# Graph network, second layer: rows of x W selected by a slot-to-node matrix instead of windows loaded from memory and a permutation

**Profile.** How to read it: one execution, slowest core, us unless ns; L and a number is a source line. 1 busy time by engine, 2 the same in 40 slices (tenths; PEclk the granted TensorE clock), 3 DMA queues, 4 the chain that set the end, 5 groups by cost and what they waited for, 6 DMA issues and landing times.

```text
span 2443.5 us, 65559 instructions
## 1 busy us (share of the span) xinstructions
PE 2093.5 (86%) x16726; PEld 1891.1 (77%) x16726; DVE 1570.7 (64%) x4270; ACT 927.7 (38%) x2581; POOL 1273.3 (52%) x1307
## 2 busy tenths in 40 slices
PE   7699878888787788763699999999999998998894
PEld 7587666666666666642699999999999998888894
DVE  6488766666666666677455555555555555898897
ACT  3444333333333333332255555555555552000003
POOL 6777777777777777758244444444444442000000
PEclk9799999999999999985799999999999999999997
DMA  5577766666666666641355555555555555888885
GB/s 144 159 204 207 199 183 181 183 181 183 181 182 183 180 182 181 181 127 45 116 174 172 173 170 171 173 171 173 171 170 173 171 172 183 255 249 250 250 255 160
DMA packets 533166, 441.02 MB, mean 180 GB/s; under 512 B 63527, under 2 KB 498179, under 8 KB 533036
## 3 DMA queue, kind: packets, MB, share of 16 engines
q1 hardware_dynamic: 445072, 252.92, 37.4%
q0 software_dynamic: 53312, 138.17, 18.6%
q10 hardware_dynamic: 34652, 48.67, 6.8%
HBM read 294.01 MB, written 145.49 MB: 180 GB/s over the span
## 4 chain that ended last, share of the span: by engine, by line
PE 52%; POOL 30%; issue 11%; DMA 2%; DVE 2%; ACT 1%; DVEq 1%; SPq 0%; ACTq 0%; POOLq 0%
POOL whole L384 26%; PE z_ps L1314 12%; PE t_ps L1314 11%; PE m_ps L1293 7%; PE z_ps L1341 5%; PE s_ps L1302 4%; PE m_ps L1341 4%; PE t_ps L1341 3%; POOL whole L390 2%; DMA whole<-q_tab,src_ti 1%; PE m_ps L1223 1%; POOL m L373 1%; PE m_ps L1224 1%; DVEq L1058 1%; ACT whole L723 1%
## 5 line engine op out<-in xcount | busy, mean ns | idle before, releaser
L384 POOL DMA_INDIRECT whole<-q_tab,src_ti x784 | 752.8, 960 | 239.0 <-issue 234.7
L406 POOL DMA_INDIRECT tab<-whole,row_at x392 | 396.8, 1012 | 478.2 <-ACT whole L677 360.5
L1022 DVE TENSOR_SCALAR whole<-iota_n,late 128x384 f32<-128x384 f32 x784 | 292.8, 435 | 410.1 <-PE z_ps L1314 208.0
L1223 PE MATMUL m_ps<-ident,whole 128*128 128x128 f32 x1568 | 323.0, 288 | 172.7 <-DMA whole<-q_tab,src_ti 156.0
L1223 PEld LDWEIGHTS m_ps<-ident,whole 128*128 128x128 f32 x1568 | 241.6, 194 | 209.2 <-DMA whole<-q_tab,src_ti 128.6
L1224 PE MATMUL m_ps<-oh,win 128*128 128x128 f32 x1568 | 308.3, 279 | 0.0
L1047 DVE SCALAR_TENSOR_TENSOR whole<-iota_f,scratch,whole 128x384 f32<-128x384 f32 x440 | 272.4, 619 | 48.1 <-PE m_ps L1341 34.7
L610 ACT ACTIVATE m<-m_ps,bias 128x512 f32<-128x512 f32 x196 | 134.7, 687 | 423.7 <-PE m_ps L1224 410.7
L1314 PE MATMUL z_ps<-whole 128*128 128x129 f32 x2352 | 290.9, 281 | 0.0
L1314 PE MATMUL t_ps<-whole 128*128 128x129 f32 x2352 | 288.6, 279 | 0.0
L1314 PEld LDWEIGHTS z_ps<-whole 128*128 128x128 f32 x2352 | 272.2, 193 | 1.5
(11 more groups left out here) (248 smaller groups left out, 3184.8 us busy)
## 6 DMA issues: line engine op xcount, KB each, us to landing
win<-p_tab SPq DMA_DIRECT2D x784, 64.0 KB
seg_tab<-run_e SPq DMA_DIRECT2D x196, 256.0 KB
win<-xw_tab SPq DMA_DIRECT2D x784, 64.0 KB
whole<-tab ACTq DMA_DIRECT2D x220, 200.0 KB
whole<-tab SPq DMA_DIRECT2D x220, 200.0 KB
row_bc<-seg_row_tab SPq DMA_DIRECT2D x196, 128.0 KB
whole<-q_tab,src_ti POOLq DMA_INDIRECT x784
row_bc<-seg_row_tab SPq DMA_DIRECT2D x196, 64.0 KB
```

The costliest lines, as they stand in the source:

```text
L384: pool.indirect_dma_start(qg[:, g % RING, j, :], None, q_tab[:, :], IOA(ap=src_ti[:, t:t + 1], axis=0)).then_inc(q_ld[g % RING], 16)
L406: pool.indirect_dma_start(tab[:, :], IOA(ap=row_at[0:FR, k:k + 1], axis=0), fat[0:FR, k % RR, :], None).then_inc(fat_st[k % RR], 16)
L1022: last = V.tensor_scalar(perm[:, s, j, :], iota_n[:, 0:SLOTS], slot_t[:, ds(GT * grp(i, r) + j, 1)], None, ALU.is_equal)
L1223: mm(m1_ps[:, s, c], lhsT=qg[:, r % RING, j, :], rhs=ident[:], start=True, stop=False)
```

**Old kernel.**

| what | before |
|---|---|
| median of three runs | 2446.42 us (2445.53 to 2447.05) |
| profiled execution, its own time | 2445.3 us |
| its span | 2443.5 us |
| PE, PEld, DVE busy in the span | 2093.5 (86%), 1891.1 (77%), 1570.7 us (64%) |
| ACT, POOL busy in the span | 927.7 (38%), 1273.3 us (52%) |
| part one of the second layer, 1198 to 2049 us: PE, DVE, ACT, POOL busy of 851 us | 848.06, 430.21, 465.69, 396.84 us |
| the same, granted clock and DMA share | 0.99, 0.55 |
| part two, 2049 to 2415 us: PE, DVE busy of 366 us | 326.05, 324.10 us |
| the same, granted clock and DMA share | 0.99, 0.83 |

**Computes.**

```python
edge_index = jnp.stack([src, dst])                     # 100000 edges, sorted by dst; 6250 nodes of 128 values
# first layer, for every edge: two matmuls and relu, then the maximum over the edges of each dst
x = layernorm(x + L0(x, edge_index, ...))
# second layer: gathers the rows of node dst, adds them up at node src
dst2, src2 = edge_index[0], edge_index[1]              # the names are swapped: dst2 is src, src2 is dst
msgs = edge_weight[:, None] * x[src2]
AX = segment_sum(msgs, dst2, num_segments=6250)
x = layernorm(x + AX @ W.T + b)
```

**Change tried.** x W is computed for windows of 123 consecutive compacted nodes (`WN`, 51 windows), each with 128 rows, and stays in SBUF (`xw_cols`); the five rows left of each window carry, in two extra columns, what is added with the weight (three bf16 parts) and the key (two parts). A pair is now a chunk of 256 edges and a window: 391 + 51 - 1 = 441 of them (`NF`). VectorE builds two bf16 one-hots for each tile (`marks`): slot of the edge (384 wide) and node of the edge in the window (123 wide); ScalarE puts the five values beside the second (`meta_copy`). TensorE multiplies the two over the two tiles (`select`), ScalarE evicts the resulting 128x384 matrix as fp32 (`sel_copy`), and with it TensorE takes rows out of the window in SBUF (`fetched`), three products of 130 columns. The weight is multiplied in at the eviction, two slots on VectorE (`fat_rows`) and one on ScalarE (`fat_copy`). The loads of `xw_tab` and of its row numbers in the second layer, and its store, are gone. Part two has 490 pairs, seven loads in flight instead of ten, and seven banks instead of five. Rows of `tab` keep 400 words. Registers for the window and the chunk are loaded once for 21 pairs. What is set up once is longer. The diff, cut to its core:

```diff
-KW = D + 1
+KW = D + 2
 RW = 400
-NF = K
-NPAIR = NF + NBK - 1
-PU = 20
-PL = 10
-PS = 5
-RR = 8
+META = 5
+WN = P - META
+NW = -(-(N + 1) // WN)
+KU = -(-E // (CK * P))
+XW = D + 2
+NF = KU + NW - 1
+MU = 21
+MT = NF // MU
+MS = 3
+IB = 7
+AHEAD = 2 * IB
+NPAIR = NF + NBK
+PU = 35
+PL = 7
+PS = 7
+RR = 7
...
-        xw_tab = dram("xw_tab", [HX * P, D])
...
-        xw = whole[:, 3 * HX * D:4 * HX * D].rearrange("p (h d) -> p h d", d=D)
+        xw_cols = whole[:, 3 * HX * D:3 * HX * D + NW * XW]
+        xw = xw_cols.rearrange("p (w d) -> p w d", d=XW)
...
+        meta = sb("meta", [P, META, T], BF)
+        cid_t = key_t
+        win_off = w_t[:, 0:NF]
+        code = sb("code", [P, SLOTS], BF)
+        meta_rows = sb("meta_rows", [P, XW])
...
+                if g == 6:
+                    pool.wait_ge(tr_out, 3)
...
-            for k in range(K):
-                if k % GK == 0:
-                    pool.wait_ge(at_ev, k // GK + 1)
+            for k in range(NF):
+                if k % IB == 0:
+                    pool.wait_ge(at_ev, k // IB + 1)
...
-            sp.wait_ge(run_done, G)
-            for r in range(UN):
-                rows1(0, r)
-            for b in range(HX // GT):
-                sp.wait_ge((xw_even, xw_odd)[b % 2], b // 2 + 1)
-                sp.dma_start(xw_tab.rearrange("(h p) d -> p h d", p=P)[:, b * GT:(b + 1) * GT, :], xw[:, b * GT:(b + 1) * GT, :]).then_inc(xw_st, 16)
-            sp.wait_ge(xw_st, 16 * (HX // GT))
-            for r in range(UN):
-                windows(xw_tab, 0, r, UN)
-            with sp.Fori(1, IT) as i:
-                for r in range(UN):
-                    sp.wait_ge(mt_ps, grp(i, r - UN) + 1)
-                    sp.sem_inc(sp_waited, 1)
-                    rows1(i, r)
-                    windows(xw_tab, i, r, UN)
             for s in range(RR):
-                sp.wait_ge(fat_st[s], 16 * (K // RR))
+                sp.wait_ge(fat_st[s], 16 * (NF // RR))
...
+            act.wait_ge(m1_done, G)
+            nc.scalar.activation(xw[96:P, :, :], meta_rows[96:P, :].unsqueeze(1).to_broadcast([P - 96, NW, XW]), ACT.Copy).then_inc(meta_set, 1)
...
-                nc.scalar.activation(xw[:, b * GT:(b + 1) * GT, :], by_block(place_ps[b % len(place_ps)]), ACT.Copy).then_inc(xw_even, 1)
-            def message_ev(i, r):
...
+                n = len(wins(b))
+                nc.scalar.activation(xw[0:WN, b * GT:b * GT + n, 0:D], by_block(place_ps[b % len(place_ps)])[0:WN, 0:n, :], ACT.Copy).then_inc(xw_even, 1)
+            def meta_copy(i, r, at):
+                s = r % MS
+                if old(i, r - MS, MU):
+                    act.wait_ge(sel_ps, grp(i, r - MS, MU) + 1)
+                nc.scalar.activation(win_hot[:, s, :, WN:P], meta[:, :, ds(at, CK)].rearrange("p m j -> p j m"), ACT.Copy).then_inc(meta_ev, 1)
+            def sel_copy(i, r):
+                s = r % MS
+                act.wait_ge(sel_ps, grp(i, r, MU) + 1)
+                if old(i, r - MS, MU):
+                    act.wait_ge(fat_ps, grp(i, r - MS, MU) + 1)
+                nc.scalar.activation(sel[:, s, :], sel_bank[s], ACT.Copy).then_inc(sel_ev, 1)
+            def key_copy(i, r):
+                act.wait_ge(fat_part, grp(i, r, MU) + 1)
+                nc.scalar.activation(fat[:, r % RR, 0:SL * KW].rearrange("p (q w) -> p q w", w=KW)[:, :, D:KW],
+                                     fat_bank[r % MS][:, :, D:KW], ACT.Copy).then_inc(key_ev, 1)
             def fat_copy(i, r):
-                for c in range(GK):
...
+                q = SL - 1
+                act.wait_ge(key_ev, grp(i, r, MU) + 1)
+                nc.scalar.activation(fat[:, r % RR, q * KW:q * KW + D], fat_bank[r % MS][:, q, 0:D], ACT.Copy,
+                                     scale=fat[:, r % RR, q * KW + D:q * KW + D + 1]).then_inc(fat_ev, 1)
+            def row_at_ev(i, b):
+                n = MU // IB * i + b
+                act.wait_ge(at_ps, n + 1)
+                nc.scalar.activation(row_at[:, ds(IB * n, IB)], at_bank, ACT.Identity, bias=iota_p[:, :]).then_inc(at_ev, 1)
+            def step1(i, r, at):
+                if at:
+                    meta_copy(i, r, at[r])
+                if live(i, r - 3):
+                    key_copy(i, r - 3)
+                if live(i, r - 1):
+                    sel_copy(i, r - 1)
+                if live(i, r - 3):
+                    fat_copy(i, r - 3)
+                if r % IB == IB - 1 and live(i, r + AHEAD):
+                    row_at_ev(i, (r + AHEAD) // IB)
+            def turn1(i):
+                _, at = nc.values_load_multi_w_load_instructions(
+                    two_at[0:1, ds(MU * i, MU)], engines=bass.OrderedEngineSet([mybir.EngineType.Activation]), min_val=0, max_val=T - CK,
...
+                for r in range(MU):
+                    step1(i, r, at)
             act.wait_ge(fat_zero, 1)
...
+            row_at_ev(0, 0)
+            row_at_ev(0, 1)
+            turn1(0)
...
+            link(V.tensor_copy(meta[:, 0, :], w_t))
+            link(V.tensor_tensor(w_t, w_t, meta[:, 0, :], ALU.subtract))
+            link(V.tensor_copy(meta[:, 1, :], w_t))
+            link(V.tensor_tensor(w_t, w_t, meta[:, 1, :], ALU.subtract))
+            V.tensor_copy(meta[:, 2, :], w_t)
+            V.tensor_copy(meta[:, 3, :], blk_t[:])
+            link(V.scalar_tensor_tensor(meta[:, 4, :], blk_t[:], float(-P), key_t[:], ALU.mult, ALU.add))
+            by_tile(2, [cid_t[:, :]])
+            link(V.tensor_scalar(bound, iota_n[0:PA, 0:NW], float(WN), float(WN), ALU.mult, ALU.add))
+            link(V.tensor_tensor(base_less, base_f[:, :].rearrange("p (k c) -> p k c", c=CK)[:, :, 0].unsqueeze(1).to_broadcast([PA, NW, 4]),
+                                 bound.unsqueeze(2).to_broadcast([PA, NW, 4]), ALU.is_lt))
+            V.tensor_reduce(base_count, base_less, axis=AX_X, op=ALU.add).then_inc(base_counted, 1)
+            dve.wait_ge(win_counted, 1)
...
+            link(V.tensor_scalar(run[:, 0, 0:SLOTS], iota_n[:, 0:SLOTS], 2.0, -256.0, ALU.mult, ALU.add))
+            V.tensor_tensor(code[:], run[:, 0, 0:SLOTS], iota_n[:, 0:SLOTS], ALU.max)
...
-            V.tensor_scalar(lots[:], many[:], ROUND, ROUND, ALU.add, ALU.subtract).then_inc(lots_done, 1)
-            dve.wait_ge(lots_done, 1)
+            V.tensor_scalar(lots[:, 0:K], many[:], ROUND, ROUND, ALU.add, ALU.subtract).then_inc(lots_done, 1)
+            dve.wait_ge(lots_T_ps, 1)
+            V.tensor_copy(lots_T, lots_T_bank).then_inc(lots_T_sb, 1)
+            dve.wait_ge(lots_ps, 1)
+            V.tensor_copy(lots[:], lots_bank).then_inc(lots_sb, 1)
+            dve.wait_ge(lots_sb, 1)
...
+            link(V.tensor_scalar(third_t[:], slot_t[:], 2.0, -256.0, ALU.mult, ALU.add))
+            V.tensor_tensor(slot_t[:], slot_t[:], third_t[:], ALU.max)
...
-            V.tensor_copy(step[:], step_bank).then_inc(step_done, 1)
+            link(V.tensor_scalar(lots[:], step_bank, 1.0 / 256.0, ROUND, ALU.mult, ALU.add))
+            link(V.tensor_scalar(step_b[:, 0, :], lots[:], ROUND, 256.0, ALU.subtract, ALU.mult))
+            V.tensor_tensor(step_b[:, 1, :], step_bank, step_b[:, 0, :], ALU.subtract).then_inc(step_done, 1)
...
-            def nearby(i, r):
...
+            def marks(i, r, at):
+                s = r % MS
+                if old(i, r - MS, MU):
+                    dve.wait_ge(sel_ps, grp(i, r - MS, MU) + 1)
+                for j in range(CK):
+                    V.tensor_scalar(perm[:, s, j, :], code[:, :], slot_t[:, ds(at, CK)][:, j:j + 1], None, ALU.is_equal)
+                    last = V.tensor_scalar(win_hot[:, s, j, 0:WN], code[:, 0:WN], win_off[:, ds(grp(i, r, MU), 1)], cid_t[:, ds(at, CK)][:, j:j + 1],
+                                           ALU.add, ALU.is_equal)
+                last.then_inc(marks_done, 1)
             def later_blocks(i, r):
...
+                if old(i, r - MU, MU):
+                    dve.wait_ge(at_ps, MU // IB * i + r // IB - MU // IB + 1)
+                return V.tensor_scalar(later[:, r % MU, :], iota_f[0:NBK, 0:FR], firsts[:, ds(grp(i, r, MU), 1)], None, ALU.is_ge)
+            def fat_rows(i, r):
+                dve.wait_ge(fat_ps, grp(i, r, MU) + 1)
+                if old(i, r - RR, MU):
+                    dve.wait_ge(fat_st[r % RR], 16 * (MU // RR * i + r // RR))
+                for q in range(SL - 1):
+                    last = V.tensor_scalar(fat[:, r % RR, q * KW:q * KW + D], fat_bank[r % MS][:, q, 0:D], fat_bank[r % MS][:, q, D:D + 1], None, ALU.mult)
+                last.then_inc(fat_part, 1)
+            def step1(i, r, at):
+                if at:
+                    marks(i, r, at[r])
+                if live(i, r - 3):
+                    fat_rows(i, r - 3)
+                for o in ahead(i, r):
+                    later_blocks(i, r - r % IB + AHEAD + o).then_inc(later_done, 1)
+            def turn1(i):
+                _, at = nc.values_load_multi_w_load_instructions(
```

(193 more changed lines are left out.)

108 lines of the change are left out of this document (20 added, 88 removed).

**Forecast.** VectorE was to bound part one at 1.66 us a pair. 2446 - 119 (part one) + 42 (node blocks) + 10 (fewer loads in flight) + 6 (set-up) gave 2385 us, range 2290 to 2490 us.

**Effect.** Run time went up by 9.9%.

The kernel after takes 2689.12 us (median of 8 runs, 2686.95 to 2695.71) against 2447.2 us (8 runs): ratio 1.0991, 95% interval 1.0979 to 1.1003. It is 242 us slower, and 304 us above what was predicted. The profiled execution took 2698.51 us, with a span of 2696.5 us.

A forecast was written before the change was run, and what follows sets the result against it.

The forecast's parts named there:

- VectorE becomes the limit of a pair, at 1.66 us.: Second layer's part one: two wide compares at 0.33 us plus five narrow operations at 0.2 us make VectorE the limit.
- the 0.33 us of the fp32 one: Part one: time put on each wide VectorE compare, read from four 384-wide compares taking 1.32 us in the old trace.
- TensorE needs about 1.24 us for a pair.: Part one: 0.74 us fp32 records, two bf16 products at 0.2 us, 0.1 us row-number products; 1.24 instead of 2.15 us.
- 441 times 1.66 us is 732 us.: Part one's length as pairs times VectorE's pace: 732 us against 851 us, 119 us less.
- The second part costs 42 us for 50 more node blocks, and 10 us for seven loads in flight instead of ten.: Part two: 50 more node blocks at 0.83 us a pair add 42 us; fewer loads in flight add 10 us.
- Set-up 6 us net.: Start of the kernel: longer set-up, net of the stored table that goes away, adds some 6 us.
- The way to slower: hand-offs between the engines set a pace of 2.0 us.: Part one: VectorE, ScalarE, TensorE hand-offs make it 882 us, the whole 2535 us; slower by any way had chance 0.16.

**Why the prediction was wrong: the pace of a pair was right, the loads between the turns were not in the sum.**

The kernel came out 242 us slower where 62 us faster was predicted. The main cause is the start address of the register loads. The change has three engines load 21 positions each into registers for every 21 pairs, and VectorE 17 or 18 at a time in part two. A pair is a chunk of 256 edges with a window in part one, and a tile of rows with a node block in part two. About three of four of the former loads (47 of 63) and 20 of 28 of the latter start off a multiple of 16 bytes, counted from the start of their tables, and such a load takes 3.8 to 5.6 us instead of 1.3 to 1.9 us, with the engine standing still. Padding the tables so that every load starts at a multiple of 16 bytes, and changing nothing else, brought 2689 us to 2584 us (part one's tables) and to 2499 us (part two's as well): 191 of the 242 us. Moving the old kernel's table by 4 bytes made that kernel 102 us slower, 2446 to 2548 us. The prediction had no term for these loads in either part.

- *VectorE becomes the limit of a pair, at 1.66 us.* Right: with the tables padded, the median distance of pairs is 1.66 us. The parts were off in both directions: a wide bf16 compare takes 0.23 us to the next instruction, not the 0.33 us of the fp32 one, and a scaling out of PSUM about 0.26 us, not 0.2 us. With two of each to a pair these errors nearly cancel, so that the sum came out this close is luck.
- *TensorE needs about 1.24 us for a pair.* Right at the full granted clock: where it catches up, it starts a pair every 1.23 us (1617.20, 1618.43, 1619.66 us). Behind a gap, at a granted clock of 0.50, it starts one every 2.2 us (1610.89, 1613.13, 1615.33 us), slower than VectorE's 1.66 us, and the prediction had no such stretch.
- *"441 times 1.66 us is 732 us."* This is the step that failed. It takes the pace within a turn for the length of the part. At the start of each turn three engines load registers, and their loads mostly add up; that this is so because only three pairs are in flight between them is argued, not tested. In the kernel as changed a turn of 21 pairs takes 44.4 us in the mean where 21 times 1.65 us, the median within a turn, is 34.7 us; with all loads short it takes 39.1 us. Part one took 921 us to its last compare, and 815 us with its loads short. Which load counts can be read off the turns: of the turns as changed, those with every load long take 46 to 47 us, those with VectorE's or with TensorE's short about 42.5 us, those with ScalarE's alone short 46 to 47 us; ScalarE's is hidden behind the others. The trace before had such a load, 20 words in 1.35 us, and the prediction put no price on it.
- *The second part costs 42 us for 50 more node blocks, and 10 us for seven loads in flight instead of ten.* It cost 167 us. With its position loads at multiples of 16 bytes too it cost 77 us. Seven tile loads in flight was a term of the right kind, but small: with ten in flight and the position loads left as they were, the kernel took 21 us less, and with the position loads padded VectorE's waits on tile loads were 38.8 us against 13.4 us before. Whether ten in flight would give that back there was not run.
- *Set-up 6 us net.* It took 13 us up to the first compare of part one.
- *The way to slower: hand-offs between the engines set a pace of 2.0 us.* The mean was 2.09 us, but for another reason: the hand-offs are the same in the run with padded tables, where the mean is 1.85 us and the median 1.66 us.

The gap costs more than its own length. In the old kernel with its table moved by one word each load was 3.1 us longer, 69 us in all, and the loss was 102 us. Behind one of its gaps, in which TensorE stood 4.73 us, twelve matmul records took 2.92 us, and 3.5 us later 1.50 us; the granted clock over its part two was 0.88 instead of 0.99, and VectorE's adds waited 26.0 us for TensorE's sums instead of 1.6 us. The new kernel's granted clock is 0.50 (1.2 of 2.4 GHz) over 12 us behind one such gap and 1.00 in the 23 us after. Over part two it was 0.90 as changed and 0.99 with the loads padded. So part of the loss is TensorE at half clock.

Two other readings fell with the padded tables. One is that the branch back to the loop's start costs the time. The Trainium skill has such a rule (Runtime: NRT & Kernel Launch, Instruction fetch mechanics): a taken branch to a page outside the fetched window stalls for the fetch. The loops and branches are the same with padded tables, and the gaps shrank all the same, so it isn't what made them long here. The other is the number of words: 18 words took 4.05 us and 20 words 1.35 us.

With the loads cured the change is still 2.1% slower than before (1.0197 to 1.0231). In the spans, 12 us more of set-up and 77 us more of part two stand against 33 us less of part one. What the 4.4 us left at each turn (39.1 less 34.7 us) are is not tested. The trace shows two things there: the three short loads of 1.6 to 1.9 us, and TensorE at half clock behind them, for part one's mean granted clock is still 0.90 with the loads short.

**What to carry to other kernels.**

Positions that engines load into registers in bulk should start at a multiple of 16 bytes for each load: pad the table's stride, here 21 to 24 words. A loop's length is its mean step, with what happens once a turn in it; a median pace times a count misses it, above all where, as here, several engines do once-a-turn work one after another. A gap that ends with "issue" on one engine after another is the sign; the rows of the load's own line then show how long it takes.

**What the runs showed of the hardware that was not expected.**

- A register load's length depends on where it starts. At a multiple of 16 bytes 20 words took 1.35 us on VectorE and 21 words 1.61 (TensorE) to 1.87 us (VectorE); off it, 20 words took 4.50 us and 21 words 4.75 (ScalarE) to 5.5 us (VectorE, TensorE). The first is 0.07 to 0.09 us a word, the second 0.22 to 0.26 us a word. A multiple of 32 isn't needed: TensorE's loads of turns 4 and 8 start 336 bytes apart, 16 more than a multiple of 32, and took 1.62 and 1.61 us.
- The lengths look as if a load went by steps of four words from a multiple of 16 bytes, and word by word off it. From a multiple of 16 bytes, 17 words (four fours and one more) and 20 words (five fours) both took 1.35 us, and 18 words (four fours and two more) took 1.58 us, 0.26 to 0.27 us for each step. Off it, 17, 18, 20 and 21 words took 3.84, 4.05, 4.50 and 4.75 us, 0.225 us for each word. This is an estimate from these rows that no run was made to test, and it gives too little for the 21 words of VectorE and TensorE off a multiple of 16 bytes (5.5 us). Loads of a single word (`tile_at`) show no such difference: in the kernel before they took 0.27 to 0.31 us on SyncE and ScalarE, from successive words of their table.
- The Trainium skill (Runtime: NRT & Kernel Launch, Instruction fetch mechanics) gives about 200 ns a register, even in bulk, for the runtime's own loads; those here are the kernel's, from SBUF. The loads off a multiple of 16 bytes come near it with 0.22 to 0.26 us a word, the others are two to three times as fast. The Trainium skill (SBUF — State Buffer, Specifications) states 16-byte cachelines, which fits the step at 16 bytes; that they are its cause is not shown.
- A VectorE compare of 384 bf16 values and one of 123 took the same 0.22 to 0.23 us to the next instruction.
